# An older order of the first and middle rows, and additions that skip empty places

**Trace summary.** One profiled execution on the slowest core, in us unless ns is written; L12 is line 12 of the kernel. 1 busy time (PEld: TensorE's weight loads), 2 busy tenths in 40 slices (PEclk: granted clock), 3 DMA queues, 4 the chain that ended last, 5 costly groups with the idle time before them and its releaser, 6 DMA issues.

```text
span 1623.6 us, 26011 instructions
## 1 busy us (share of the span) xinstructions
PE 1393.9 (86%) x6762; PEld 993.7 (61%) x6763; DVE 1108.8 (68%) x1549; ACT 936.9 (58%) x2422; POOL 493.5 (30%) x367
## 2 busy tenths in 40 slices
PE   1658998899999979999997999999853679999996
PEld 0336776554788745488873557876323557777774
DVE  2325668784978888487897758786876346666663
ACT  2445877435877833688783468777311346666652
POOL 0000001000002463100255210042442766666664
PEclk8679999999999999999998999999985789999998
DMA  7240798753268874336787425676932479999985
GB/s 270 105 145 28 197 302 205 200 138 102 59 158 228 185 201 114 106 89 160 215 207 187 102 87 128 161 190 149 233 87 93 98 156 247 237 237 230 247 189 68
DMA packets 137436, 265.44 MB, mean 163 GB/s; under 512 B 45945, under 2 KB 47434, under 8 KB 128513
## 3 DMA queue, kind: packets, MB, share of 16 engines
q0 software_dynamic: 36480, 126.75, 35.1%
q1 hardware_dynamic: 75120, 86.70, 18.2%
q10 hardware_dynamic: 25744, 50.87, 9.9%
HBM read 170.57 MB, written 46.21 MB: 134 GB/s over the span
## 4 chain that ended last, share of the span: by engine, by line
PE 42%; DMA 27%; DVE 12%; issue 10%; ACT 5%; POOL 2%; SPq 2%; POOLq 1%; DVEq 0%; ACTq 0%
DMA out<-y_ring,add_ids 14%; PE bank L671 10%; PE bank L694 7%; PE bank L654 5%; DMA y<-state 3%; DMA wout<-in_wout 3%; DMA y<-dbu 3%; PE pair L615 2%; PE pair L617 2%; PE pair L616 2%; DMA c_bc<-bc_dram 2%; PE bank L532 2%; PE pair L532 2%; DVE dbu L2033 1%; DVE state L2117 1%
## 5 line engine op out<-in xcount | busy, mean ns | idle before, releaser
L694 PE MATMUL bank<-wout,o_t 128*128 128x512 f32 x512 | 248.1, 641 | 23.5 <-DMA wout<-in_wout 19.2
L671 PE MATMUL bank<-v_aug,probs 128*128 128x129 f32 x2048 | 248.4, 276 | 7.6 <-ACT probs L1346 5.9
L671 PEld LDWEIGHTS bank<-v_aug,probs 128*128 128x128 f32 x2048 | 239.8, 192 | 23.9 <-ACT probs L1346 18.4
L2779 POOL DMA_INDIRECT lists<-entry,slot x128 | 205.1, 1603 | 100.3 <-DVE slot L2275 61.2
L1346 ACT ACTIVATE probs<-bank 128x512 f32<-128x512 f32 x256 | 152.9, 608 | 86.0 <-PE bank L654 40.0
L694 PEld LDWEIGHTS bank<-wout,o_t 128*128 128x128 f32 x512 | 103.8, 207 | 155.5 <-issue 155.1
L1355 ACT ACTIVATE decay<-delta,neg_a 128x511 f32<-128x511 f32 x256 | 165.1, 729 | 30.7 <-DVE state L2112 16.0
L2794 POOL DMA_DIRECT2D y<-dbu x32 | 29.0, 907 | 414.4 <-DVE dbu L2117 276.2
L2890 POOL DMA_INDIRECT out<-y_ring,add_ids x68 | 125.1, 1840 | 92.2 <-DMA out<-y_ring,add_ids 71.1
L2112 DVE TENSOR_TENSOR_SCAN state<-decay,state 128x1024 f32<-128x1024 f32 x64 | 144.8, 2280 | 4.9 <-ACT decay L1355 4.2
L2112 DVE TENSOR_TENSOR_SCAN dbu<-decay,dbu 128x1024 f32<-128x1024 f32 x64 | 144.3, 2279 | 5.1 <-ACT decay L1355 3.6
(11 more groups left out here) (242 smaller groups left out, 2846.1 us busy)
## 6 DMA issues: line engine op xcount, KB each, us to landing
y<-dbu POOLq DMA_DIRECT2D x32, 1024.0 KB, 9.9
wq<-wq_dram POOLq DMA_DIRECT2D x30, 1024.0 KB, 9.8
y<-state POOLq DMA_DIRECT2D x28, 1024.0 KB, 10.4
w_raw<-in_w_exp ACTq DMA_DIRECT2D x32, 768.0 KB
wout<-in_wout SPq DMA_DIRECT2D x64, 256.0 KB, 5.4
b_bc<-bc_dram SPq DMA_DIRECT2D x64, 256.0 KB, 4.4
c_bc<-bc_dram SPq DMA_DIRECT2D x64, 256.0 KB, 5.3
w_raw<-in_w_exp ACTq DMA_DIRECT2D x32, 512.0 KB
```

The lines of the kernel that those rows point to most:

```text
L671: mm = pe.matmul(bank_o[half][:, (t % 2) * (DH + 1):(t % 2 + 1) * (DH + 1)], probs[:, k, t * P:(t + 1) * P], v_aug[:, k, :], start=(k == 0 ...
L694: mm = pe.matmul((bank_o + bank_s)[t][:], o_t[:, h, t * P:(t + 1) * P], wout[:, h % 4, :], start=(h == 0), stop=(h == H - 1))
L2779: pool.indirect_dma_start(out=lists, out_offset=bass.IndirectOffsetOnAxis(ap=slot[:, t, k:k + 1].bitcast(U32), axis=0), in_=entry[:, t, :] ...
```

**Old kernel.**

| | before |
|---|---|
| time, median of 3 runs | 1625.5 us (1621.89 to 1635.25) |
| profiled execution's own time | 1625.38 us |
| its span | 1623.6 us |
| PE / DVE / ACT / POOL busy | 1393.9 / 1108.8 / 936.9 / 493.5 us |
| adds issued, in the whole and in 1340 to 1580 us | 68 and 51 |
| loads of `add_ids` | 68, of 0.5 KB |

**Reference program.**

```python
x = x + _L0_attn_ref(_layernorm(x), ...)                # 16 heads of 128, one key/value head
x = x + _L0_xattn_ref(ctx_1024, _layernorm(x), ...)     # state scan, 512 channels, 16 states
x = x + _L0_ffn_ref(_layernorm(x), ...)                 # 32 experts, inner width 192
# inside the experts:
topv, topi = jax.lax.top_k(probs, TOP_K)                # TOP_K = 8
topv = topv / jnp.clip(topv.sum(axis=-1, keepdims=True), 1e-12)
scaled = topv * layer_alpha
active = scaled >= TAU                                  # TAU = 0.05, with a fallback to the best one
routing_weights = topv * active                         # then normalized to a sum of 1
...
gu = x @ w_gu.T
g, u = jnp.split(gu, 2, axis=-1)
h = jax.nn.silu(g) * u
acc = acc + h @ w_d.T * c_e[:, None]
```

**Change tried.** The lists of steps of all engines for the first row and the middle rows are put in another order; the last row's stay. Beside that:

- The adds get a bound, `bounds_check=NTOK - 1`, above which a place's row is not moved.
- The load of a block's weights takes all 33 columns of the list, the token number too.
- ScalarE copies that number into `add_ids` ahead of weighing the block; GpSimd waits for this (`ids_ok`) and not for a load of its own.
- The sync engine's separate loads of `add_ids`, with their waits, are gone.

```diff
-        meta = sb("meta", [P, N_META, NE])
+        meta = sb("meta", [P, N_META, LIST_COLS])
...
             def load_get(q, r, row):
 
-                sp.dma_start(meta[:, bass.ds((q * QUAD + r) % N_META, 1), :].rearrange("p o c -> p (o c)"), lists[bass.ds(row, P), 0:NE]).then_inc(S[f"get_in{r}"], 16)
+                sp.dma_start(meta[:, bass.ds((q * QUAD + r) % N_META, 1), :].rearrange("p o c -> p (o c)"), lists[bass.ds(row, P), :]).then_inc(S[f"get_in{r}"], 16)
                 sp.dma_start(get_ids[:, r:r + 1], lists[bass.ds(row, P), NE:].bitcast(I32), allow_slow_non_contiguous=True).then_inc(S[f"get_in{r}"], 16)
-
-            def load_add(r, row):
-                sp.dma_start(add_ids[:, r:r + 1], lists[bass.ds(row, P), NE:].bitcast(I32), allow_slow_non_contiguous=True).then_inc(S[f"add_in{r}"], 16)
...
                     load_get(q, r, row)
-                    if first:
-                        load_add(r, row)
-                    elif not early or q * QUAD + r - 6 >= QUAD:
-                        add_tokens(q - (2 if r < 2 else 1), (r + 2) % QUAD)
-
-            def add_tokens(q, r):
-
-                row = list_row(q, r)
-                wait_apart(sp, S[f"added{r % 2}"], q * 32 + (ADDED0 + (r // 2 - 1) * 16))
-                load_add(r, row)
...
             def weigh(blk, e):
                 wait_apart(act, S["y_ps"], blk + 1)
+                act.activation(add_ids[:, bass.ds(blk % QUAD, 1)], meta[:, bass.ds(blk % N_META, 1), NE:].rearrange("p o c -> p (o c)").bitcast(I32), ACT.Copy).then_inc(S["ids_ok"], 1)
...
             def first_row():
-                split_wq(SPLIT_ORDER[0])
                 first_stats(0, 0)
                 first_stats(0, 1)
                 dve.wait_ge(S["w_in_sb"], 16 * N_W)
...
                 convolution(0, 0)
+                convolution(0, 1)
                 first_norm(0, 2)
-                split_wq(SPLIT_ORDER[1])
                 first_norm(0, 3)
-                split_wkv()
                 norm_lo(0, 0)
                 norm_lo(0, 1)
-                split_wq(SPLIT_ORDER[2])
-                convolution(0, 1)
+                split_wkv()
+                split_wq(SPLIT_ORDER[0])
                 norm_lo(0, 2)
                 norm_lo(0, 3)
-                softplus(0)
+                split_wq(SPLIT_ORDER[1])
+                split_wq(SPLIT_ORDER[2])
...
             def add(r):
 
                 pool.indirect_dma_start(out=out, out_offset=bass.IndirectOffsetOnAxis(ap=add_ids[:, r:r + 1].bitcast(U32), axis=0),
-                                        in_=y_ring[:, r, :], in_offset=None, compute_op=ALU.add).then_inc(S[f"added{r % 2}"], 16)
+                                        in_=y_ring[:, r, :], in_offset=None, bounds_check=NTOK - 1, oob_is_err=False, compute_op=ALU.add).then_inc(S[f"added{r % 2}"], 16)
...
                 landed = [landed_before(q, r), landed_before(q, r + 1)]
                 for i in range(2):
-                    wait_apart(pool, S[f"add_in{r + i}"], q * 16 + 16)
-                for i in range(2):
+                    wait_apart(pool, S["ids_ok"], q * QUAD + (r + i + 1))
                     wait_apart(pool, S["yb_ok"], q * QUAD + (r + i + 1))
```

More of the change, by code:

```diff
@@ L412, in row @@
                 load_bc(b, 10)
+                load_bc(b, 11)
                 next_first(r)
-                load_bc(b, 11)
-                next_ctx(r)
                 load_bc(b, 12)
                 load_wout(b, 4)
+                load_wout(b, 6)
                 load_bc(b, 13)
+                next_ctx(r)
                 load_wout(b, 5)
-                load_wout(b, 8)
-                load_wout(b, 6)
-                load_wout(b, 9)
                 load_bc(b, 14)
                 load_wout(b, 7)
+                load_wout(b, 8)
+                load_wout(b, 9)
                 load_bc(b, 15)
+                load_wout(b, 10)
+                load_wout(b, 13)
                 load_wout(b, 11)
-                load_wout(b, 10)
                 load_wout(b, 12)
@@ L434, in row @@
                 load_bc(r, 0)
+                load_bc(r, 2)
+                load_wout(r, 3)
+                store_x2(b)
                 load_wout(r, 0)
-                load_bc(r, 2)
                 load_bc(r, 3)
                 load_bc(r, 4)
-                store_x2(b)
+                load_wout(r, 1)
                 load_bc(r, 5)
+                store_xf(b)
+                load_wout(r, 2)
                 next_x(r)
[L442 to L445, removed]
                 load_bc(r, 6)
@@ L753, in first_row @@
                 scan_in(0, 2)
+                scan_in(0, 3)
                 norm_tr(0, 0)
-                scan_in(0, 3)
                 norm_tr(0, 1)
+                scan_params(0)
                 norm_tr(0, 2)
-                scan_params(0)
                 norm_tr(0, 3)
                 step_size(0, 0)
+                step_size(0, 1)
                 keys_values(0, 0)
-                step_size(0, 1)
+                step_size(0, 2)
+                step_size(0, 3)
                 keys_values(0, 1)
-                step_size(0, 2)
                 keys_values(0, 2)
-                step_size(0, 3)
                 q_piece(0, 0, 0)
+                keys_values(0, 3)
                 q_piece(0, 0, 1)
-                keys_values(0, 3)
+                key_tr(0)
                 q_piece(0, 0, 2)
                 q_piece(0, 0, 3)
-                key_tr(0)
                 q_tr(0, 0, 0)
+                q_tr(0, 0, 1)
                 scores(0, 0, 0)
+                q_tr(0, 0, 2)
                 scores(0, 0, 1)
-                q_tr(0, 0, 1)
                 scores(0, 0, 2)
@@ L878, in row @@
                 scores(b, 11, 3)
+                values(b, 11, 0)
+                values(b, 11, 1)
+                q_tr(b, 3, 0)
                 head_tr(b, 10)
-                values(b, 11, 0)
-                q_tr(b, 3, 0)
-                values(b, 11, 1)
                 q_tr(b, 3, 1)
@@ L917, in row @@
                 out_proj(b, 3)
+                head_tr(b, 15)
                 norm_tr(r, 0)
                 out_proj(b, 4)
+                out_proj(b, 5)
                 norm_tr(r, 1)
                 norm_tr(r, 2)
-                out_proj(b, 5)
+                out_proj(b, 6)
                 norm_tr(r, 3)
-                head_tr(b, 15)
-                out_proj(b, 6)
-                q_piece(r, 0, 0)
+                out_proj(b, 7)
                 keys_values(r, 0)
@@ L1004, in row @@
                 values(r, 4, 1)
+                scores(r, 5, 1)
                 q_piece(r, 2, 0)
+                q_piece(r, 2, 1)
                 scores(r, 5, 2)
+                out_tr(b, 0)
                 scores(r, 5, 3)
-                out_tr(b, 0)
-                q_piece(r, 2, 1)
+                scores(r, 6, 0)
+                head_tr(r, 4)
+                values(r, 5, 0)
                 out_tr(b, 1)
-                scores(r, 6, 0)
-                values(r, 5, 0)
-                head_tr(r, 4)
                 values(r, 5, 1)
                 scores(r, 6, 1)
-                q_piece(r, 2, 2)
                 out_tr(b, 2)
@@ L1019, in row @@
                 scores(r, 6, 3)
+                head_tr(r, 5)
+                scores(r, 7, 0)
+                values(r, 6, 0)
                 out_tr(b, 3)
+                q_piece(r, 2, 2)
                 q_piece(r, 2, 3)
-                scores(r, 7, 0)
+                values(r, 6, 1)
                 scores(r, 7, 1)
-                values(r, 6, 0)
-                head_tr(r, 5)
-                values(r, 6, 1)
                 logits(b)
@@ L1430, in first_row @@
                 neg_rates()
+                first_seed(0)
                 scan_pad(0, 0)
+                scan_pad(0, 1)
+                scan_pad(0, 2)
                 split_wkv()
+                scan_pad(0, 3)
+                scan_u(0)
+                norm_hi(0, 0)
+                norm_hi(0, 1)
                 split_wq(SPLIT_ORDER[0])
-                split_wq(SPLIT_ORDER[1])
[L1435 to L1438, removed]
-                split_wq(SPLIT_ORDER[2])
-                scan_pad(0, 3)
-                norm_hi(0, 1)
-                scan_u(0)
-                scan_rows(0)
                 norm_hi(0, 2)
                 norm_hi(0, 3)
+                scan_rows(0)
+                split_wq(SPLIT_ORDER[1])
                 step_parts(0, 0)
                 step_parts(0, 1)
-                split_wq(SPLIT_ORDER[3])
+                split_wq(SPLIT_ORDER[2])
                 step_parts(0, 2)
@@ L1467, in first_row @@
                 q_copy(0, 0, 0)
+                q_copy(0, 0, 1)
                 exps(0, 0, 0)
+                q_copy(0, 0, 2)
                 exps(0, 0, 1)
@@ L1521, in first_row @@
                 decays(0, 3)
-                divide(0, 4, 0)
-                head_copy(0, 3)
-                divide(0, 4, 1)
+                squares(0, 2, 0)
                 exps(0, 5, 2)
                 exps(0, 5, 3)
```

(181 more changed lines are left out.)

270 lines of the change are left out of this document (124 added, 146 removed).

**Predicted.** The prediction took the adding transfers to pace the expert stage, with TensorE capping its gain at 15 us. It summed 9 (steady expert stage) + 2 (its end) + 4 (first row) = 15 us, to 1610 us, range 1593 to 1630 us.

**After the run.** The kernel now needs 3.8% less time.

The changed kernel takes 1561.51 us (median of 4 runs, 1559.86 to 1569.66) against 1623.7 us (4 runs) before: a ratio of 0.9616, with a 95% interval of 0.9566 to 0.9666. It is faster by 62 us, about four times the 15 us forecast and far outside the range.

The account below looks back on a forecast made before the run.

Parts of the forecast that it names:

- the first row was counted as 4 us: First row: moving VectorE's query-weight splits behind the norms takes two splits, one of 2.20 us, off the chain; 4 us.
- The middle rows were counted as zero: Middle rows: their new order was counted as zero gain, with an uncertainty of 8 us.
- 9 + 2 us: Expert stage: 9 us from its steady part, plus 2 us from part-filled serial adds behind TensorE's last block.
- 32 of 128 rows of an add are empty: Expert stage: about 32 of 128 rows of each add are empty, and the change drops them.
- 4901 packets: Expert stage: software-queue packets in 240 us that are not adds', read as some 96 rows to a gathered block.
- an add with fewer rows lands 1 to 1.5 us sooner: Expert stage, paced by the adding transfers: dropping empty rows makes each add land 1 to 1.5 us sooner.
- 60% of the room: Expert stage: 9 us counted, under a cap of 15 us from TensorE's idle 6.37 of 120 us.
- 2 us had been counted: End of the expert stage: two serial adds (4.77 and 4.91 us) behind TensorE's last block, part-filled, give 2 us.
- ScalarE's extra copy: Expert stage: one tiny copy per block, ahead of the weighing that releases the add, returns perhaps 0.2 us.
- The strongest way to the other side: Old middle-row order costs TensorE 7 us per row, expert stage gives only 6 us: 1640 us; slower by over 1%: 0.10.

**Why the prediction was wrong.**

**The main cause.** The 62 us come mostly from the first row's order: with the first row's lists alone the kernel took 1581.66 us against 1623.51 us, 42 us off. The mechanism is an engine that works through its list in order and waits at its head for data that the rest of the list doesn't need. The kernel before put VectorE's and ScalarE's splits of the query weights ahead of the token norms; VectorE idled 26.94 us until the 4 MB load and ScalarE's split were done, and its first norm started at 34.25 us instead of 17.24 us. With only those splits, the key/value weights' and ScalarE's first step of the norm moved, the kernel took 1602.86 us, 20.7 us off. A second wait of this kind, 29.98 us for ScalarE's logarithm with the norms of keys and queries behind it, gave 3 to 4 us more in the trace when it was taken out of the way: until ScalarE had made what these norms read, at 90.11 and 94.54 us, the wait, which ended at 96.58 us, held back neither. A third, the second convolution queued behind a wait for a normed tile, gave 5.3 us to the first scores together with matching moves on ScalarE and TensorE. About 12 of the 42 us lie in later orders of the first row that no run took apart. The Trainium skill states in "PSUM — Partial Sum Buffer", section "Engine vs sequencer instructions", that the queues of ScalarE and VectorE are strict FIFO; the trace agrees: VectorE's statistics of the tokens start at 6.33 us when nothing is ahead of them, and ran at 30.13 us behind the split.

TensorE's clock is not the main cause: the granted clock of the first 60 us rose from 0.77 to 0.89, but with the first row's lists alone the same 6762 matmuls kept TensorE busy for 1390.3 us against 1393.9 us. In the whole change they take 1379.0 us, 14.9 us less, at a mean granted clock of 0.948 against 0.933, and how much of the 62 us passes through this was not isolated.

**The failed step: the first row was counted as 4 us.** The prediction took two splits of 2.20 us each off the chain, so it priced the moved instructions by how long they run. What they cost is what they wait for, plus all that queues behind. The measured term is 42 us. The number was in the same chain of waits (start us, us, what), right ahead of the splits:

```profile
11.67 14.21 DMA o_t<-in_wq
```

These are 14.21 us of waiting for the load of the query weights. The busy shares there warned too: TensorE was busy 70.18 of the first 140 us.

**The middle rows were counted as zero, with 8 us of uncertainty.** Their lists alone gave 11 us (1612.46 us), and nearly the same, 1611.85 us against 1624.1 us, came from one step of the sync engine: the load of the next context, which waits for all scores of a row, stood ahead of the load of row 12 of the scan, for which VectorE waited 5.31 us. With that one step moved, VectorE's waits for these loads between the first and the third row's store fell from 16.0 us to 0.4 us. The prediction had no term for a wait of the DMA-issuing engine.

**The expert stage was counted as 9 + 2 us; it gave 8.5 us between medians with its part alone, but elsewhere than said.** That 32 of 128 rows of an add are empty held: the page's software queue moved 122.30 MB against 126.75, which is 2173 rows of 2048 B or 32 for each of 68 adds. The way to this number was luck. The prediction took the 4901 packets that are no adds' for the rows of the 51 gathered blocks, 96 to a block. By their sizes the packets of those 240 us are 6453 of 2048 B, the adds' rows, then 2509 of 4096 B, which is two rows each and 98 rows to a block, and 2453 of 4 and 8 B, which carry no row.

The step that fell is that an add with fewer rows lands 1 to 1.5 us sooner and so shortens every block. With this part alone the adds on the chain of waits landed in 6.71 us on average, against 6.72 us before, and GpSimd's wait for them in 240 us went from 51.9 to 58.4 us. Blocks 8 to 67 (of 128 places each) take 4.69 us each before and after. Whether the adds or TensorE set this pace stays open, as the two are about equally long: the chain of waits runs mostly through the adds before, and through TensorE from 1260 to 1437 us in the changed kernel, at the same 4.69 us. TensorE, busy 113.63 of 120 us, was already as full as it is after the change (111.49); in 240 us of the kernel before its matmuls waited 8.2 us for VectorE's low part of the tokens and only 1.9 us for an add. The prediction named TensorE as the cap and still let the adds take 60% of the room. The gain that the traces show clearly is at the end: from the last weighing to the end of the span it took 9.1 us in the whole change and 9.9 us with this part alone, against 13.1 us before and 12.1 to 14.5 us in the other kernels with the old expert stage, where 2 us had been counted. Whether the bound, the copied token numbers or the missing loads give it was not isolated. Blocks 0 to 8 took 47.1 us instead of 51.7 us in the whole change, but 49.8 us with this part alone, which is within the 49.2 to 51.7 us of kernels without it. ScalarE's extra copy took 13.8 us over 68 blocks, 0.20 us each, as counted, and it shows nowhere in the cadence.

**The strongest way to the other side** was that the middle rows' order costs 7 us a row. It didn't happen; the range was too narrow for two reordered regions that had been priced from two instructions.

**What to carry to other kernels.**

When a change reorders an in-order engine's list, price each moved step by the wait at its head and by what stands behind it, not by its duration: find the load or engine that it waits for in the timeline, and see from when on the steps behind could have started, as only that part of the wait is a cost. Look first at the stretches where the busiest engine is half idle, above all the start, and at the DMA-issuing engine's list, where one wait holds back loads that have nothing to do with it. Before counting on a faster transfer, look whether its time to landing goes with its size at all, and whether a second resource, here TensorE, is nearly as long as the transfers: either one leaves the cadence as it is.

**What the runs showed of the hardware.**

A row that an add with a bound leaves out does not leave the queue, it only shrinks: the software queue has 36480 packets in both kernels, and in the traces' packet records 2181 of them go from 2048 B to 8 B (packets of 8 B: 1209 before, 3390 after; of 2048 B: 8768 before, 6587 after). An 8-byte packet of that queue takes 10 ns on average after the change, where a 2048-byte one takes 209 ns. So nearly all of the row's transfer is saved, and the DMA engines' share in the steady part is 0.86 against 0.94, but the time until an add has landed is not shorter with 96 rows than with 128 (6.71 us on average with the expert stage's part alone, 6.72 us before). GpSimd's time for an add's issue is unchanged, 1621 ns in the median before and 1615 ns after.
